# An early root of one value on ACT, and five products of zeros on PE, in a transformer block on one core

### What does this kernel compute?

```python
xn = _layernorm(x, axis=-1)          # (x - mean) / sqrt(var + 1e-5)
x = x + attn(xn) + ffn(xn)
# attn: q, k (rotated, elu + 1), v; per head S = S * b + k v^T, y = q S / (q z + eps); y @ Wo + bo
# ffn:  silu(xn @ gate_w) * (xn @ up_w) @ down_w
#       + 8 experts of each token, by top-k of products of queries and keys,
#         silu(xn . down_embed) * softmax weights, times up_embed
```

### Which lines change?

ACT takes the root of a single value, the constant in `eps`, before root(0); the wait for that constant moves to it, and load_exp, which writes the same unread tile, waits for it. VectorE first writes zeros into 256 columns of `ropeA`, and PE, ahead of its wait for the identity matrix, multiplies them five times into bank 7, which nobody reads before its first product of the kernel's own. The products are float32, 128x128 by 128x256.

```diff
+WARM = 5
...
-            bg_in bo_in ue_in wo_in x_again0 x_again1 x_again2 x_again3 v_zero ones_ready eps_ready stat_ready aggr_ready
+            bg_in bo_in ue_in wo_in x_again0 x_again1 x_again2 x_again3 v_zero ones_ready eps_ready warm_ready stat_ready aggr_ready
...
+            def load_root():
+
+                act.wait_ge(S["eps_ready"], 1)
+                a.activation(spare[:], eps[:], ACT.Sqrt).then_inc(S["spare_done"], 1)
+
             def root(b):
                 at = slice(2 * BLOCKS[b][0], 2 * BLOCKS[b][-1] + 2)
-                if b == 0:
-                    act.wait_ge(S["eps_ready"], 1)
                 act.wait_ge(S["aggr_ready"], 2 * BLOCKS[b][-1] + 2)
                 a.activation(std[:, at], mv[:, at, 1], ACT.Sqrt, bias=eps[:]).then_inc(S["std_ready"], 1)
 
             def load_exp():
 
                 act.wait_ge(S["std_ready"], len(BLOCKS))
+                act.wait_ge(S["spare_done"], 1)
                 a.activation(spare[:], std[:, 0:1], ACT.Exp).then_inc(S["spare_done"], 1)
...
+            load_root()
             root(0)
             plain_x(0)
             xnT_hi(0)
...
+            def warm_up():
+
+                pe.wait_ge(S["warm_ready"], 1)
+                for i in range(WARM):
+                    t_.matmul(bank[7][:, 0:2 * P], ropeA[:, 0, 0:P], ropeA[:, 0, 0:2 * P], start=True, stop=True)
+
...
+            warm_up()
             pe.wait_ge(S["ident_in"], 16)
             for kind, i in FRONT:
...
+            v.memset(ropeA[:, 0, 0:2 * P], 0.0).then_inc(S["warm_ready"], 1)
             moments(0)
             variances(0)
             scales(0)
```

### What does the profiler show before the change?

How to read it: one execution, slowest core, us unless ns; L and a number is a source line. 1 busy time by engine, 2 the same in 40 slices (tenths; PEclk the granted TensorE clock), 3 DMA queues, 4 the chain that set the end, 5 groups by cost and what they waited for, 6 DMA issues and landing times.

```text
span 180.6 us, 4832 instructions
## 1 busy us (share of the span) xinstructions
PE 165.8 (92%) x1934; PEld 134.0 (74%) x1934; DVE 121.2 (67%) x321; ACT 69.1 (38%) x146; POOL 71.8 (40%) x89
## 2 busy tenths in 40 slices
PE   0299699999989999999999999999999999999993
PEld 0145588888767777788987778888778889888982
DVE  0399996999999999989546667946379242233210
ACT  0456997915944529400093331149312400400000
POOL 6011940049707656169620590094246068000000
PEclk9999999999999999999999999999999999999999
DMA  5999800000002103040012000000110010000101
GB/s 177 271 408 420 325 0 7 0 0 25 4 0 40 54 5 89 4 87 4 0 33 58 4 4 2 0 29 4 53 38 4 0 62 0 0 4 0 62 0 58
DMA packets 4786, 10.54 MB, mean 58 GB/s; under 512 B 567, under 2 KB 1870, under 8 KB 4638
## 3 DMA queue, kind: packets, MB, share of 16 engines
q1 hardware_dynamic: 4478, 9.86, 15.8%
q0 software_dynamic: 144, 0.33, 1.2%
q10 hardware_dynamic: 144, 0.07, 0.2%
HBM read 9.19 MB, written 1.06 MB: 57 GB/s over the span
## 4 chain that ended last, share of the span: by engine, by line
PE 78%; DVE 12%; ACT 4%; issue 2%; DMA 2%; ACTq 0%; DVEq 0%
PE bank L701 33%; PE bank L882 16%; PE bank L896 8%; PE bank L893 4%; PE bank L864 3%; PE bank L821 3%; PE bank L856 2%; PE bank L873 2%; PE bank L800 2%; DMA work<-x 2%; PE bank L839 2%; DVE deT L343 2%; PE bank L790 2%; DVE stats L946 1%; DVE xnT L969 1%
## 5 line engine op out<-in xcount | busy, mean ns | idle before, releaser
L882 PE MATMUL bank<-down,mid 128*128 128x256 f32 x128 | 29.0, 382 | 0.0
L882 PEld LDWEIGHTS bank<-down,mid 128*128 128x128 f32 x128 | 24.7, 196 | 2.5
L701 PE MATMUL bank<-xnT,gate_p 128*128 128x512 f32 x96 | 25.1, 399 | 0.6 <-DVE mid L1098 0.6
L701 PE MATMUL bank<-xnT,up_p 128*128 128x512 f32 x96 | 25.4, 403 | 0.1
L701 PEld LDWEIGHTS bank<-xnT,gate_p 128*128 128x128 f32 x96 | 17.6, 188 | 4.5 <-issue 1.0
L701 PEld LDWEIGHTS bank<-xnT,up_p 128*128 128x128 f32 x96 | 17.4, 188 | 4.1 <-issue 0.6
L422 POOL TENSOR_TENSOR qz<-phi,zt 128x256 f32<-128x256 f32 x8 | 7.3, 906 | 30.5 <-DVE zt L1109 30.5
L408 POOL TENSOR_TENSOR ropeA<-ropeA,phi 128x256 f32<-128x256 f32 x16 | 13.3, 849 | 11.6 <-DVE phi L981 11.6
L597 ACT ACTIVATE sil<-bank 128x512 f32<-128x512 f32 x16 | 9.6, 598 | 21.4 <-PE bank L701 21.2
L701 PE MATMUL bank<-early_p,xnT 128*128 128x272 f32 (+1 forms) x84 | 16.5, 342 | 0.4 <-DVE xnT L969 0.4
L896 PE MATMUL bank<-ue,coef 128*128 128x256 f32 x64 | 15.1, 379 | 0.0
(11 more groups left out here) (144 smaller groups left out, 310.1 us busy)
## 6 DMA issues: line engine op xcount, KB each, us to landing
work<-x SPq DMA_DIRECT2D x4, 256.0 KB, 5.5
prob<-w_gu SPq DMA_DIRECT2D x2, 512.0 KB, 10.0
mid<-w_gu SPq DMA_DIRECT2D x2, 512.0 KB, 11.1
down<-w_down SPq DMA_DIRECT2D x1, 1024.0 KB, 13.5
phi<-x SPq DMA_DIRECT2D x4, 256.0 KB, 3.5
out<-phi SPq DMA_DIRECT2D x4, 256.0 KB, 2.9
carry<-carried SPq DMA_DIRECT2D x7, 128.0 KB, 2.9
early<-w_vr SPq DMA_DIRECT2D x1, 528.0 KB, 8.0
```

The source lines that it names most:

```text
L701: mm = t_.matmul(out_, lhs(a), rhs(b), start=i == 0, stop=i == n - 1)
L882: mm = t_.matmul(place("down", g)[:, 0:HID], mid[:, m, group_cols(g, HT)], down[:, m, :], start=m == 0, stop=m == MC - 1)
```

### How long did it take before?

| | |
|---|---|
| time, median of 3 runs | 182.09 us |
| profiled execution, its own time | 182.63 us |
| its span in the profile | 180.6 us |
| granted TensorE clock, mean | 1.0 |
| PE busy | 165.8 us (92%) |
| PE weight loads busy | 134.0 us (74%) |
| VectorE (DVE) busy | 121.2 us (67%) |
| ACT busy | 69.1 us (38%) |
| POOL busy | 71.8 us (40%) |
| chain that ended last, by engine | PE 78%, DVE 12%, ACT 4%, issue 2%, DMA 2% |

### What was expected?

The prediction took the start of PE's dense stretch, paced by the first 256 tokens' normalisation, as the bound: 1.28 + 0.3 = 1.6 us, 182.1 - 1.6 = 180.5 us, between 179.8 and 181.4 us.

### Faster or slower?

Run time stayed within half a per cent, down by 0.42%.

The changed kernel takes 181.76 us in the median of 18 runs (180.36 to 182.59), against 182.43 us of the kernel before measured beside it, also 18 runs. The ratio is 0.9958, with a 95% interval of 0.9941 to 0.9975: faster by 0.42%, or 0.77 us, about half of the 1.6 us forecast and outside the range.

The account below looks back on a forecast made before the run.

Parts of the forecast that it names:

- The table load of 1.28 us leaves the path: First normalisation, ACT: an early root loads the table while x is on its way, taking 1.28 us off the path.
- The products end before x is normalised, and leave PE at the faster pace: PE before the first transposes: zero products end by about 6 us; faster transposes save up to 0.48 us, counted as 0.3.
- the term of 0.3 us: First four transposes on PE: the gain counted from the later pace, out of up to 0.48 us.
- The next loads of x do not hold the front up: Head: the slowest x load lands at about 10 us, its moments are needed near 12, so most of 1.6 us passes.
- What the head gains or loses reaches the end nearly whole, as PE is full: From 30 us on PE is busy 69.05 of 70 us in fixed order, so the head's 1.6 us reaches the end.
- A loss, as the earlier front lays VectorE and POOL operations on one another in the stretch up to 26 us: Up to 26 us: overlaps or late weights lose the 1.6 us and half a microsecond more, 182.6 us; slower: chance 0.02.

### Why the forecast gain came only by half

The forecast was 1.6 us: 1.28 us for the table load of ACT, taken off the path of the first normalisation, and 0.3 us for faster transposes behind the products of zeros, all of it passed on to the end by a PE that is full. Measured were 0.77 us.

**The main cause is a third cost that the sum did not have: the one VectorE instruction that writes the zeros makes the last receipt of the output, and with it the end, come 1.18 us later, in every trace.** From the start of the last VectorE operation to the end of the span it took 2.85 us before and 4.03 us after the change. With the zeros written by POOL, and everything else of the change kept, it was 2.85 us again, and the kernel took 180.69 us, ratio 0.9882 (0.9816 to 0.9947): in the medians 1.76 us faster than the kernel before, at 182.45 us beside it, and 2.15 us by the ratio, from only four runs. That this lies close to the 1.6 us forecast is partly luck: in the trace the time from x to the last work was 2.22 us shorter, which holds 0.4 us that the sum did not have, from a subtraction, as said below. With the early root and the zeros alone, no products, the end was 4.03 us, and the kernel took 181.95 us against 181.02 us for the early root by itself, measured in another set. The intervals of these times overlap (0.9931 to 0.9994 and 0.9906 to 0.9978 of the kernel before); what carries the cause is the end of the span, which is the same to 0.01 us in five traces with the instruction and in the three without it.

Point by point:

- *The table load of 1.28 us leaves the path.* Right. It ran from 1.16 to 2.44 us, while x was on its way, and with the early root alone the time from the arrival of x to the last work was 1.33 us shorter (172.22 against 173.55 us). The Trainium skill, page "ScalarE: Activation LUTs", section "What ACT_TABLE_LOAD costs", gives about 1283 ns for the load; the trace agrees, with 1.28 us.
- *The products end before x is normalised, and leave PE at the faster pace.* The first half is right (5.58 us, the transposes began at 5.92). The second depends on the execution: the four transposes took 0.67 us in one trace of the same kernel and 1.08 in another, where also a later run of twelve products took 3.09 instead of 1.77 us at a granted clock of half speed, which PE's wait behind them absorbed. So the term of 0.3 us was 0.41 us in the one and nothing in the other. With both halves of the change the time from x to the last work was 2.17 us shorter than before in the one and 1.53 us in the other. The Trainium skill, page "TensorE: Matmul & The Clock Gate", section "Part 1: The HAM clock gate", says that the moment of the rise varies from run to run of the same kernel; the traces agree (the granted clock's record begins at 5.21 us in the one and at 7.29 us in the other, with the same instructions).
- *The next loads of x do not hold the front up.* Right; VectorE went from one load's statistics to the next without a wait for DMA. Not forecast was 0.42 us from VectorE's subtraction of the weights' low part, 1.23 instead of 1.65 us, which now ends before POOL's long copy of 0.85 us begins.
- *What the head gains or loses reaches the end nearly whole, as PE is full.* This is the step that failed: the time behind the last work was taken as unchanged, and it grew from 2.85 to 4.03 us. The gain did reach the last matmul, 2.61 us in the profiled execution (0.44 us of it because x landed earlier). It did not reach the end of the span whole, since behind the last matmul there is a store and a wait for its receipts, the sixteen steps of the semaphore that SyncE waits for. In the two traces of the changed kernel the 2.17 and 1.53 us from the head, less 1.18 us, leave 0.99 and 0.35 us; the 0.77 us measured lie between them.
- *A loss, as the earlier front lays VectorE and POOL operations on one another in the stretch up to 26 us.* It did not come in that size. Small ones did: VectorE's normalisation of the fourth group met POOL's copy and took 0.64 instead of 0.41 us in the second trace of the changed kernel, and 0.82 us with the early root alone.

How the instruction acts is shown in part. In all five traces with it, an instruction fetch of 8 KB runs for 0.31 us right ahead of the last receipt, whose packet starts as the fetch ends, and which lands 1.2 us after the others; in the three traces without it, the fetch comes over a microsecond after the end of the span. VectorE's list has 448 recorded instructions with it and 447 without, and neither more PE, ACT nor POOL instructions did the same. No other added VectorE instruction was tried. That the fetch belongs to VectorE follows from this by elimination; the trace does not name its engine. An earlier fetch of the same kind points the same way: it comes behind VectorE's 186th recorded instruction in the five traces, and behind the 195th in the three. The fetch explains 0.3 us directly. In the profiled execution of the changed kernel the last data ahead of the late receipt had moved at 177.42 us, 0.19 us behind the rest and before the fetch began, and the receipt then took 1.04 us from its packet to the semaphore, where the others took about 0.35 us. Why both, stays open, and so does whether the fetch delays the receipt or only comes with what does. The Trainium skill, page "DMA: Bandwidth & Descriptors", section "Anatomy of one DMA — SWDGE (gpsimd) path", says of DMAs that GpSimd issues that the semaphore cannot be updated until the last byte is confirmed to have landed. This store was issued by SyncE; its trace has the same order, with all data moved at 177.42 us and the last receipt at 178.76. The Trainium skill, page "Runtime: NRT & Kernel Launch", section "Instruction fetch mechanics", calls the cost of crossing an instruction block mostly hidden. If the late fetch is such a crossing, which the trace does not say, it was not hidden here: the end came 1.18 us later, and the measurement decides.

Also open is the scatter of 2.2 us between executions of the changed kernel. Part of it is not the change's: the kernel before scattered by 0.84 us beside the changed kernel, but by 1.54 and 1.95 us in the two later sets, and with the early root alone the scatter was 2.35 us. The traces show two sources, the arrival of x between 3.61 and 4.50 us, and the clock's level between 5 and 22 us, but no experiment separated them. With the early root and the zeros alone, the lower level from 18.49 to 21.90 us came with a last work 0.71 us later after x than with the early root by itself.

### What carries over to other kernels?

A term for what stands behind the last operation belongs in every forecast: compare the span's end with the last work in both traces before looking for the loss in the middle. A helper instruction is not free because its engine is idle; put it on another engine and see whether the end moves, as here, where the same zeros made the end 1.18 us longer from VectorE and no longer from POOL. A table load that waits for data with its first function is worth asking for early: that half of the change alone did as well as the whole within the interval (ratios 0.9942 and 0.9958, medians 181.02 and 181.76 us). That the products of zeros add anything to it is not shown: even with the zeros from POOL, where the end is as short, the ratio of 0.9882 (0.9816 to 0.9947) overlaps that of the early root alone (0.9906 to 0.9978).

### What did the runs show of the hardware that was not expected?

- With one instruction more on VectorE, in the first microsecond, an instruction fetch ran among the last store's receipts instead of after the end: fifteen receipts came within 0.17 us and the sixteenth 1.17 us later.
- The granted clock falls back after short idle stretches in some executions only: behind 1.71 us without work it fell in one trace of the kernel (twelve products in 3.09 us) and not in another (1.77 us).
- A 1024-wide VectorE subtraction took 1.65 us when POOL's copy had begun 0.28 us ahead of it, and 1.23 us by itself. When the subtraction began first, by 0.20 us, it took 1.22 us and the copy 1.73 instead of 0.85 us.
